# Adding the turned row maxima to q_st by a TensorE matmul and a ScalarE copy

**Trace summary.** How to read it: one execution, slowest core, us unless ns; L and a number is a source line. 1 busy time by engine, 2 the same in 40 slices (tenths; PEclk the granted TensorE clock), 3 DMA queues, 4 the chain that set the end, 5 groups by cost and what they waited for, 6 DMA issues and landing times.

```text
span 209.2 us, 4853 instructions; the slowest of 8 cores (208.2 to 209.3 us)
## 1 busy us (share of the span) xinstructions
PE 202.4 (97%) x1869; PEld 161.2 (77%) x1869; DVE 166.0 (79%) x332; ACT 147.0 (70%) x305; POOL 42.5 (20%) x66
## 2 busy tenths in 40 slices
PE   8899998999999999999999999999999999999994
PEld 8897886554455545444468999998999999999993
DVE  2596899789999899984956988886898788978552
ACT  2474425788878888798833988885888888888550
POOL 8126980002021643508002004100000000000000
PEclk9999999999999999999999999999999999999999
DMA  6973376679800002301400055555155555000001
GB/s 134 262 247 117 123 304 267 259 255 273 277 5 3 0 5 81 122 0 38 166 0 3 0 204 205 201 183 179 53 190 208 201 202 201 0 3 0 0 3 50
DMA packets 7079, 26.27 MB, mean 126 GB/s; under 512 B 1384, under 2 KB 3312, under 8 KB 5008
## 3 DMA queue, kind: packets, MB, share of 16 engines
q1 hardware_dynamic: 7056, 25.96, 36.7%
HBM read 19.98 MB, written 0.26 MB: 97 GB/s over the span
## 4 chain that ended last, share of the span: by engine, by line
PE 85%; ACT 5%; DVE 4%; DMA 3%; issue 1%; SPq 1%; DVEq 0%
PE psum L1342 22%; PE psum L1362 22%; PE psum L1248 13%; PE psum L1062 9%; PE psum L1124 8%; PE psum L1235 7%; ACT prob L618 3%; DMA wk_raw<-in_wk 3%; DVE mx L762 1%; PE psum L1139 1%; ACT o_sb L609 1%; PE psum L1192 1%; PE psum L1154 1%; DVE divided L825 1%; PE psum L1392 1%
## 5 line engine op out<-in xcount | busy, mean ns | idle before, releaser
L762 DVE TENSOR_REDUCE mx<-psum 128x2 f32<-128x800 f32 (+2 forms) x64 | 61.4, 989 | 6.8 <-PE psum L1124 6.5
L618 ACT ACTIVATE prob<-psum 128x512 f32<-128x512 f32 (+1 forms) x112 | 57.2, 567 | 13.0 <-PE psum L1235 10.6
L889 DVE TENSOR_TENSOR w_lo<-w_raw,w_hi 128x512 fp32r<-128x512 f32 x56 | 38.4, 686 | 12.1 <-ACT w_hi L603 12.0
L1362 PE MATMUL psum<-w_hi,h_hi 128*128 128x256 f32 x128 | 36.1, 282 | 0.0
L1362 PE MATMUL psum<-w_hi,h_lo 128*128 128x256 f32 x128 | 35.9, 281 | 0.0
L1362 PE MATMUL psum<-w_lo,h_hi 128*128 128x256 f32 x128 | 35.8, 280 | 0.0
L1248 PE MATMUL psum<-prob,v_sb 128*17 128x256 f32 (+1 forms) x416 | 35.1, 385 | 0.5
L603 ACT ACTIVATE w_hi<-w_raw 128x512 fp32r<-128x512 f32 x56 | 35.2, 629 | 0.0
L1342 PE MATMUL psum<-xT_hi,w_hi 128*128 128x256 f32 x128 | 33.2, 281 | 0.1
L660 ACT ACTIVATE r_sb<-psum,cols_c 128x256 f32<-128x256 f32 x64 | 30.2, 473 | 4.2 <-PE psum L1342 2.9
L1342 PE MATMUL psum<-xT_hi,w_lo 128*128 128x256 f32 x128 | 32.9, 280 | 0.0
(11 more groups left out here) (176 smaller groups left out, 276.8 us busy)
## 6 DMA issues: line engine op xcount, KB each, us to landing
w_raw<-in_W SPq DMA_DIRECT2D x16, 1024.0 KB, 5.9
k_st<-kp_hi SPq DMA_DIRECT2D x14, 200.2 KB, 2.3
k_st<-kp_lo SPq DMA_DIRECT2D x7, 200.2 KB, 2.3
ctx_raw<-in_ctxT SPq DMA_DIRECT2D x2, 400.0 KB, 8.5
q_st<-qp_hi SPq DMA_DIRECT2D x4, 128.0 KB, 2.3
ctx_raw<-in_ctxT SPq DMA_DIRECT2D x1, 402.0 KB, 5.7
ctx_raw<-in_ctxT SPq DMA_DIRECT2D x1, 399.0 KB, 10.0
k_st<-kp_hi SPq DMA_DIRECT2D x6, 50.0 KB, 1.9
```

Source lines behind the costliest of these rows:

```text
L618: eng.activation(prob[gs % PR][0:r, 0:len(tiles), h, :], score_bank(gs, h)[0:r, 0:S * len(tiles)] .rearrange("p (n s) -> p n s", s=S), ACT ...
L762: eng.tensor_reduce(mx2[:, g % 2, st, :, c], slot_of(item).rearrange("p (h t) -> p h t", h=HG)[:, :, 0:real_width(c)], AX.X, ALU.max).then ...
L889: eng.tensor_tensor(dst, raw, hi.bitcast(fp32), ALU.subtract).then_inc(S_("we_lo"), 1)
L1362: last = eng.matmul(expert_out(e, i), (h_hi, h_lo)[a][j % HR][:, 128 * i:128 * i + 128], w2[e % 2][c][:, f, :], start=(f == 0 and (i == 0 ...
```

**Old kernel.**

| | before |
|---|---|
| median of the runs | 211.32 us (211.2 to 212.8) |
| profiled execution | 211.08 us, span 209.2 us on its core |
| PE busy | 202.4 us (97%) |
| DVE busy | 166.0 us (79%) |
| ACT busy | 147.0 us (70%) |
| POOL busy | 42.5 us (20%) |
| chain that ended last | PE 85%, ACT 5%, DVE 4%, DMA 3% |
| L762 row maxima of the units, DVE | x64, 61.4 us |
| L618 exponentials, ACT | x112, 57.2 us |
| L1248 weighing of values, PE | x416, 35.1 us |
| L1124 units, PE | x128, 25.9 us |
| L1235 scores by keys, PE | x208, 23.8 us |
| granted TensorE clock | 1.0 of full speed |

**Task.**

```python
def attention(q, k, v, wq, bq, wk, bk, wv, bv, wo, bo):      # 16 heads of 16
    qh, kh, vh = split(q @ wq + bq), split(k @ wk + bk), split(v @ wv + bv)
    scores = einsum('bhsk,bhtk->bhst', qh, kh) / sqrt(16)
    attn = softmax(scores, axis=-1)
    return merge(einsum('bhst,bhtk->bhsk', attn, vh)) @ wo + bo

x = x + tanh(g_xattn[0]) * attention(layernorm(x), ctx, ctx, ...)     # x 4x512x256, ctx 4x1601x256
x = x + tanh(g_ffn[0]) * moe(layernorm(x))   # 8 experts, 256 -> 1024 -> 256, entmax gates, all experts run
```

**Change tried.** The turn opens its PSUM group with the identity times the group's rows of `q_st`, a 128x256 matmul, and the two matmuls of the maxima accumulate on it. ScalarE copies the sum back into `q_st` (`fill_q`), behind the exponentials of step 5 of the group before; VectorE no longer reads the turn's slot. The counts on `slot_read` leave the turns out, and what waited for a turn's read waits for `q_filled`.

```diff
--- before.py
+++ after.py
@@ -226,6 +226,7 @@
         PRO = with_turn(0, units(0, 0, UNITS))
 
         ITEM_PLAN = ((0, 1), (0, 1), (1, 0), (1, 1), (0, 1), (0, 1), (1, 1))
+        TURN_STEP = 5
         FOLD_AT = (1, 3)
         QUARTER = S // GP
         GK = NG // KT
@@ -247,18 +248,22 @@
         THROUGH = PRO + [item for steps in ITEMS for first, second in steps for item in first + second] \
             + [("last", NG - 1)]
         pos_of = {item: i for i, item in enumerate(THROUGH)}
-        LAST_FOLD = pos_of["last", NG - 1]
+        LAST_FOLD = ("last", NG - 1)
 
         def folded(k):
             return range(GK * k, min(GK * k + GK, NG - 1))
 
-        FIRST_FOLD = pos_of["fold", 0]
+        FIRST_FOLD = ("fold", 0)
 
         def slot_of(item):
             return slot[pos_of[item] % 2]
 
-        def slot_needs(item):
-            return pos_of[item] - 1
+        def reads(end):
+
+            return sum(item[0] != "turn" for item in THROUGH[:end])
+
+        def reads_after(item):
+            return reads(pos_of[item] + 1)
 
         def last_rows_of_attn():
             w = HG * DK
@@ -608,6 +613,12 @@
                         eng.wait_ge(S_("slot_made"), pos_of["fold", (g - NO) // GK] + 1)
                     eng.activation(o_sb[:, g % NO, :], pv_acc[:, 0:S], ACT.Copy).then_inc(S_("o_copied"), 1)
 
+                def fill_q(g):
+                    item = ("turn", g)
+                    eng.wait_ge(S_("slot_made"), pos_of[item] + 1)
+                    eng.activation(q_st[:, g, :], slot_of(item)[:, 0:S], ACT.Copy).then_inc(S_("q_filled"), 1)
+
+                fill_q(0)
                 for g in range(NG):
                     for step in range(STEPS):
                         gs = g * STEPS + step
@@ -623,6 +634,8 @@
                             evacuate(LATE_V[gs])
                         if g and step == LAG_V - 1:
                             copy_output(g - 1)
+                        if step == TURN_STEP and g + 1 < NG:
+                            fill_q(g + 1)
                 copy_output(NG - 1)
 
                 rows = last_rows_of_attn()
@@ -764,7 +777,7 @@
                                       AX.X, ALU.max).then_inc(S_("slot_read"), 1)
                     if u == UNITS - 1:
 
-                        eng.wait_ge(S_("slot_read"), pos_of[item] + 1)
+                        eng.wait_ge(S_("slot_read"), reads_after(item))
                         if g > 1:
                             eng.wait_ge(S_("late_m_step"), (g - 1) * SPLIT_STEPS)
                         eng.tensor_reduce(mx[:, :, :], mx2[:, g % 2, :, :, :], AX.X, ALU.max).then_inc(S_("mx_made"), 1)
@@ -776,12 +789,8 @@
                             if i + 1 < SPLIT_STEPS:
                                 eng.wait_ge(S_("m_step"), i + 1)
 
-                def maxima_in(g):
-
-                    item = ("turn", g)
-                    eng.wait_ge(S_("slot_made"), pos_of[item] + 1)
-                    eng.tensor_tensor(q_st[:, g, :], slot_of(item)[:, 0:S], q_st[:, g, :].bitcast(fp32), ALU.add)\
-                       .then_inc(S_("slot_read"), 1)
+                def past_turn(g):
+
                     if g == 0:
                         prepare_routes()
 
@@ -851,11 +860,11 @@
                 maximum_at(0, 7)
                 for u in range(TURN_AFTER):
                     maximum_at(1, u)
-                maxima_in(0)
+                past_turn(0)
                 for u in range(TURN_AFTER, LEAD):
                     maximum_at(1, u)
 
-                READ = dict(unit=maximum, turn=maxima_in, fold=divide, last=divide_last)
+                READ = dict(unit=maximum, turn=past_turn, fold=divide, last=divide_last)
                 for kind, *more in THROUGH[len(PRO):]:
                     if (kind, *more) == ("fold", 0):
 
@@ -1109,8 +1118,12 @@
 
 
                 def wait_slot(item):
-                    if slot_needs(item) > 0:
-                        eng.wait_ge(S_("slot_read"), slot_needs(item))
+
+                    at = pos_of[item]
+                    if at > 1:
+                        eng.wait_ge(S_("slot_read"), reads(at - 1))
+                        if THROUGH[at - 2][0] == "turn":
+                            eng.wait_ge(S_("q_filled"), THROUGH[at - 2][1] + 1)
 
                 def max_unit(g, st, c, u):
                     item = ("unit", g, st, c, u)
@@ -1135,16 +1148,18 @@
                     else:
                         eng.wait_ge(S_("late_m_step"), g * SPLIT_STEPS)
                     wait_slot(item)
+                    eng.matmul(slot_of(item)[:, 0:S], ident_r[:, :], q_st[:, g, :], start=True, stop=False,
+                               skip_group_check=True)
                     for i in range(ST):
                         last = eng.matmul(slot_of(item)[:, 128 * i:128 * i + 128],
                                           mpad[:, i, :, :].rearrange("p h r -> p (h r)"), ident_r[:, :],
-                                          start=True, stop=True)
+                                          start=False, stop=True, skip_group_check=True)
                     last.then_inc(S_("slot_made"), 1)
 
                 def fold_output(k):
                     item = ("fold", k)
                     sums, values = sums_and_values(item, S)
-                    eng.wait_ge(S_("slot_read"), FIRST_FOLD)
+                    eng.wait_ge(S_("slot_read"), reads(pos_of[FIRST_FOLD]))
                     if k:
                         eng.wait_ge(S_("rec_made"), k)
                     for dst, fold, done in ((sums, fold_sum, S_("sums_made")), (values, fold_v, S_("slot_made"))):
@@ -1159,7 +1174,7 @@
                 def fold_last(g):
                     item = ("last", g)
                     sums, values = sums_and_values(item, QUARTER)
-                    eng.wait_ge(S_("slot_read"), LAST_FOLD)
+                    eng.wait_ge(S_("slot_read"), reads(pos_of[LAST_FOLD]))
                     eng.wait_ge(S_("o_copied"), g + 1)
                     for dst, fold, done in ((sums, fold_sum, S_("sums_made")), (values, fold_v, S_("slot_made"))):
                         for n in range(GP):
@@ -1268,14 +1283,14 @@
                     eng.wait_ge(S_("attn_hi"), k + 1)
                     for a, c in ((0, 0), (0, 1), (1, 0)):
                         if a == 1:
-                            eng.wait_ge(S_("slot_read"), pos_of["fold", k] + 1)
+                            eng.wait_ge(S_("slot_read"), reads_after(("fold", k)))
                         for i in range(ST):
                             project_out(k, i, a, c)
 
                 def last_project(i):
 
                     eng.wait_ge(S_("attn_hi"), KT)
-                    eng.wait_ge(S_("slot_read"), pos_of["fold", KT - 1] + 1)
+                    eng.wait_ge(S_("slot_read"), reads_after(("fold", KT - 1)))
                     eng.wait_ge(S_("last_hi"), i + 1)
                     project_out(KT - 1, i, 0, 0)
                     project_out(KT - 1, i, 0, 1)
@@ -1287,7 +1302,7 @@
                     g, step = divmod(gs, STEPS)
                     if step == 0:
 
-                        eng.wait_ge(S_("slot_read"), pos_of["turn", g] + 1)
+                        eng.wait_ge(S_("q_filled"), g + 1)
                     scores(gs)
                     if gs in LATE_V:
                         project(LATE_V[gs])
```

**Forecast.** The prediction took TensorE to bound the attention groups; 0.84 us (matmul) + 0.3 (ScalarE's copy) - 0.2 (prologue) made about +0.9 us on 211.3, so 212.2 us, range 211.0 to 213.5.

**Effect.** Change in run time: +0.43%.

| | before | after |
|---|---|---|
| median of the runs | 211.37 us | 212.30 us |
| ratio | | 1.0043, 95% interval 1.0025 to 1.0061 |
| profiled execution | 211.08 us, span 209.2 us | 212.44 us, span 210.5 us |
| PE busy | 202.4 us | 203.5 us |
| DVE busy | 166.0 us | 162.2 us |

The kernel became slower by about 0.9 us. The medians are those of 20 executions of each kernel.

A forecast was written before the change was run, and what follows sets the result against it.

The forecast's parts named there:

- TensorE bounds the attention groups; VectorE only follows: Attention groups: TensorE busy 8.72 of 8.80 us is the bound; removing VectorE's 0.42 us additions counts nothing in steady groups.
- The case for the other side: Attention groups: if VectorE's lag holds TensorE, each loses up to 0.3 us, and seven groups end at about 209.2 us.
- A matmul of 128x256 costs 0.12 us, in seven groups, 0.84 us: Turn on TensorE: one added matmul per turn, paid in full by seven groups at 0.12 us, 0.84 us.
- ScalarE hides the copy in the steady groups: Steady groups: the copy of about 0.39 us on ScalarE is hidden, since ScalarE idles 0.70 us soon after.
- ScalarE's copy costs 0.3 us once, in the group that makes no more units: Group without further units: the copy stands among eight back-to-back exponentials of 4.23 us, before waiting scores; +0.3 us once.
- The prologue gives back 0.2 us: Prologue, where TensorE waits on VectorE: removing VectorE's addition may give back 0.2 us once.

**Why the prediction was right, and which terms were not.**

The forecast was 212.2 us, +0.9 us on before; measured were 212.30 us against 211.37 us, ratio 1.0043 (1.0025 to 1.0061). The main cause is the added TensorE matmul: 0.12 us per group in an engine that was busy 8.72 of a group's 8.80 us. With that matmul and VectorE copying the sum back the kernel was 0.8 us slower, ratio 1.0041 (1.0026 to 1.0056); with ScalarE's copy and no matmul it was the same as before, 1.0006 (0.9986 to 1.0026). With none, one and two such matmuls per turn a steady group took 8.80, 8.92 and 9.04 us, on every core to within 0.01 us.

The words used: a unit is a block of scores that TensorE makes and VectorE takes row maxima from; the turn is the step in which TensorE turns a group's maxima. Each of the eight groups has one, and one small reduction on VectorE that ends its maxima. The first stage runs from the first reduction to the second and holds the first turn, six steady groups follow, and the last stage runs from the eighth reduction to the experts and holds the eighth turn.

- **TensorE bounds the attention groups; VectorE only follows.** Right. VectorE was busy 8.20 of 8.80 us in a group, which looks like a second limit, yet when its 0.42 us addition was replaced by the copy on ScalarE, with nothing added on TensorE, the group stayed at 8.80 us. As the copy alone costs nothing there (below), the relief was worth nothing. VectorE then idled 0.63 us before the next maximum, until TensorE had made the next unit. The case for the other side, 0.3 us gained per group and an end at 209.2 us, rested on VectorE's lag holding TensorE in the steady groups, and this measurement refutes it.
- **A matmul of 128x256 costs 0.12 us, in seven groups, 0.84 us.** The price is right, and was read from the distance of starts of other matmuls of that shape, not from the record's duration, 0.39 us. It was charged in full from the second reduction on: 6 x 0.12 us in the steady groups and 0.13 us (19.77 to 19.90) in the last stage, together 0.85 us. The Trainium skill, "TensorE: Matmul & The Clock Gate", section "Back-to-back issue gap", gives 262 cycles at 2.4 GHz for 256 columns, as the gap of a matmul by itself, without its weight load. By it the matmul would cost an estimated 0.109 us; the traces show 0.12 us and they decide.
- **ScalarE hides the copy in the steady groups.** Right. With the copy made twice these groups stayed at 8.92 us. It holds ScalarE for 0.28 us only, since the next activation starts before its recorded 0.38 us are over.
- **ScalarE's copy costs 0.3 us once, in the group that makes no more units.** Wrong: it costs nothing there. With the matmul added, the last stage took 19.89 us when VectorE copied and 19.90 us when ScalarE did. The step that failed was to read "eight exponentials, 4.23 us" as work back to back, six of full size and, last in the row, two small ones over 65 keys. In the trace after, the six take 3.42 us from start to start (93.16 to 96.58) and the two small ones 0.64 us, together 4.06, so about 0.17 us of waiting was folded into that merged row: ScalarE waited for the last, short scores. The added matmul delays those scores by 0.12 us more, which makes about 0.29 us, and the copy's 0.28 us fits in just there. A second copy at the same place did cost its price: the stage went from 19.90 to 20.16 us, with TensorE waiting 0.28 us for the exponentials. Without the matmul, where the gap is smaller, one copy showed 0.05 us of cost (19.77 to 19.82); 0.28 less 0.17 would be 0.11 us, so this reckoning holds only to about 0.06 us.
- **The prologue gives back 0.2 us.** Nearly right for the move, though no row had been named for it: 0.15 us without the matmul (9.96 to 9.81 us), 0.13 us with it (10.04 to 9.91 us). But the first group has a turn as well, and its matmul was left out of the sum, which charged seven of the eight: it takes 0.10 us (9.81 to 9.91 us), so that stage gains 0.05 us net.

Summed by stages: -0.05 + 6 x 0.12 + 0.13 = +0.8 us, where the forecast had -0.2 + 0.84 + 0.3 = +0.9 us. The two misses, a copy that cost nothing and a first turn that was not charged, pull against each other (-0.3 and +0.1), and a gain counted 0.05 us too high adds to the second. The term of the matmul stands on its own; that the total came out as near as 0.1 us is in part luck. The remaining 0.1 us between +0.8 in the stages and +0.9 in the medians is inside the interval of the ratio, and no run here assigns it.

**What to carry to other kernels.**

Moving work off an engine that was 93% busy (8.20 of 8.80 us) paid nothing in the groups in which that engine's next instruction waited for TensorE; look at what the relieved engine's next instruction waits for. Its idle time grew by about the 0.42 us taken away, from 0.18 to 0.63 us with the move alone; with the matmul added it was 0.74 us. In the prologue, where TensorE waits for that work, the same move gave 0.15 us. Price an added matmul in a full TensorE by the distance between starts of its like, and check in the same way whether a row that merges many instructions holds a gap: count times the single duration against the row's length. Of two equal small copies at one place on ScalarE the first cost nothing (19.89 to 19.90 us for the stage) and the second its full price (19.90 to 20.16 us), so slack is worth measuring by doubling what is said to be free.

**What the runs showed of the hardware that was not expected.**

With the copy made twice, two of the eight cores of the profiled execution took 11.6 us for the first stage instead of 10.2, and these two set the kernel's time. Busy times by window of one of them, core 2 (window, length, PE, PEld, DVE, ACT, POOL, then granted clock, DMA share, GB/s):

```profile
30.00:32.00 2.00, 1.48 (x12) 1.11 (x10) 1.90 (x6) 0.60 (x1) 0.08 (x1) 1.00 0.49 169
32.00:34.00 2.00, 1.60 (x12) 1.10 (x13) 1.68 (x5) 0.66 (x2) 0.00 (x0) 0.99 0.52 183
34.00:36.00 2.00, 2.00 (x10) 1.67 (x12) 1.18 (x2) 1.47 (x3) 0.00 (x0) 0.50 0.78 314
36.00:38.00 2.00, 2.00 (x15) 1.78 (x12) 0.99 (x1) 1.09 (x2) 0.00 (x0) 0.66 0.76 308
38.00:40.00 2.00, 1.92 (x21) 1.12 (x19) 1.04 (x2) 1.41 (x3) 0.00 (x0) 1.00 0.84 343
```

The granted clock fell to 0.50, the 1.2 GHz level, in the window from 34 us, after two windows in which TensorE was busy 1.48 and 1.60 of 2.00 us, and was back at 1.00 in the one from 38. It cost the core 1.4 us. What TensorE did in those two windows does not tell the cores apart: core 7 of the same execution was busy the same 1.48 and 1.60 us and kept its clock (the same columns),

```profile
30.00:32.00 2.00, 1.48 (x12) 1.11 (x11) 1.90 (x6) 0.60 (x1) 0.07 (x1) 1.00 0.58 198
32.00:34.00 2.00, 1.60 (x12) 1.10 (x12) 1.68 (x5) 0.66 (x2) 0.00 (x0) 1.00 0.60 231
34.00:36.00 2.00, 2.00 (x18) 1.63 (x17) 1.94 (x3) 1.79 (x4) 0.00 (x0) 1.00 0.86 346
```

and core 0 of the kernel before, busy 1.53 and 1.54 us in them, kept it too. In the profiled executions of the other kernels no core shows such a fall between 33 and 37 us. Over all executions with a clock on record, a core with a mean clock of 0.991 or 0.992 appears in five of the six with the copy made twice, and in six of the 74 of the other kernels, the kernel before and the whole change among them. It is seen in the times as well: the three of the four executions behind this kernel's median in which a core had a mean clock of 0.992 took 213.17 to 213.44 us, and the one in which none had took 212.51 us. So with 0.28 us of further waiting in the prologue such losses, five times as large as the waiting, became frequent. That the waiting makes them frequent is likely, but was not tested by itself, and what decides which core is hit stays open.
